# Node stage of a graph layer: steps of 1024 nodes in place of 512, with new PSUM shares and engine orders

## What was changed

The node stage goes from 98 steps of 512 nodes to 49 steps of 1024, with eight nodes on each partition and four gathers in each step. Most operations of the stage are twice as wide: 1024 elements on each partition where there were 512, 512 where there were 256; products whose result would not fit a PSUM bank are made in two halves. W1's transposed halves are no longer padded with zeros: each half is a product over its own 64 rows, rows 0 to 63 and rows 64 to 127. PSUM is shared anew (one buffer in place of two for the product with W2, two steps in place of four for the product with W1, two banks for the variance). The order of the operations in each engine's loop is new, and a step goes through its chain within 4 to 6 turns of the loop instead of 6 to 7 (VectorE, for example, from one turn ahead to four behind, before from 0 to 6 behind). The node tiles lie in buffers of the edge stage. The search for the rows of pairs follows the new numbering of nodes, with one short VectorE operation more, b2 is loaded once instead of four times and repeated by the product's reading pattern, and the zeroing of W1's tile goes.

The core of the diff follows; of the `nodes` functions the removed lines are left out, as they stand in the kernel above.

```diff
+K = 8
+NODES = P * K
+PAIRS = K // 2
...
-    NB = -(-N // GROUP)
-    NC = 2 * NB
+    NB = -(-N // NODES)
+    NC = PAIRS * NB
...
-        w1_t = sb("w1_t", [P, 2, P])
+        w1_t = sb("w1_t", [P, P])
...
+        pair_row = sb("pair_row", [P, NB, PAIRS], I32)
+        agg = quot[:, 0:4 * K * C].rearrange("p (r k c) -> p r k c", r=4, k=K)
+        x_in = rows_in[:, :, :, :, :, :].rearrange("p a t k h c -> p (a t k h c)").rearrange("p (r k c) -> p r k c", r=R, k=K)
+        o_sum = state[:, 0, 0:2 * K * C].rearrange("p (r k c) -> p r k c", r=2, k=K)
+        o_t = state[:, 0, 2 * K * C:4 * K * C].rearrange("p (r n) -> p r n", r=2)
+        sq = state[:, 1, 0:2 * NODES].rearrange("p (r h n) -> p r h n", r=2, h=2)
+        inv = state[:, 2, 0:2 * NODES].rearrange("p (r h n) -> p r h n", r=2, h=2)
+        h_n = same_bc[:, :, :].rearrange("p t n -> p (t n)").rearrange("p (r h n) -> p r h n", r=2, h=2)
+        z = work[:, 0:2].rearrange("p a s n -> p (a s n)").rearrange("p (r k c) -> p r k c", r=4, k=K)
+        z_sq = work[:, 3].rearrange("p s n -> p (s n)").rearrange("p (r k c) -> p r k c", r=2, k=K)
+        z_sum = sb("z_sum", [P, 2, K])
+        z_var = sb("z_var", [P, 2, K])
+        z_log = sb("z_log", [P, 2, K])
+        z_inv = sb("z_inv", [P, 2, K])
+        res = row_out[:, :, :, :, :, :].rearrange("p s k h w c -> p (s k h w c)").rearrange("p (r k c) -> p r k c", r=4, k=K)
...
-        ot_ps = psum[:, 0, 0:2 * P]
-        h_ps = psum[:, 1:5, :].rearrange("p s (r n) -> p s r n", r=2)
-        var_ps = psum[:, 5, :]
-        y_ps = psum[:, 6:8, 0:G * C]
+        ot_ps = psum[:, 0, :]
+        h_ps = psum[:, 1:5, :].rearrange("p (s h) n -> p s h n", h=2)
+        var_ps = psum[:, 5:7, :]
+        y_ps = psum[:, 7, :]
...
-                for q in range(2):
+                for q in range(PAIRS):
...
-            then(v.memset(w1_t[:, :, :], 0.0))
             for half in range(2):
                 rows = slice(half * C, half * C + C)
-                then(v.tensor_copy(w1_t[rows, half, :], w_ps[rows, 0:P]), last=False)
+                then(v.tensor_copy(w1_t[rows, :], w_ps[rows, 0:P]), last=False)
...
             def nodes(slot):
+                s = slot.step(-2)
+                if s:
+                    dve.wait_ge(hinv_made, s.j + 1)
+                    wait(dve, y_made, s.j - 1)
+                    v.scalar_tensor_tensor(h_n[:, s.slot % 2], h_ps[:, s.slot % 2], b1_c[:, 0:1], inv[:, s.slot % 2],
+                                           ALU.add, ALU.mult).then_inc(h_scaled, 1)
+                s = slot.step(-4)
+                if s:
+                    dve.wait_ge(z_squared, s.j + 1)
+                    wait(dve, zlog_made, s.j - 1)
+                    v.tensor_reduce(z_var[:, s.slot % 2, :], z_sq[:, s.slot % 2], AX_X, ALU.add).then_inc(zvar_made, 1)
                 s = slot.step(-3)
                 if s:
...
                     dve.wait_ge(y_made, s.j + 1)
...
+                    v.tensor_tensor(z[:, s.slot % 4], y_ps.rearrange("p (k c) -> p k c", k=K),
                                     x_in[:, s.slot], ALU.add).then_inc(z_made, 1)
                     dve.wait_ge(z_made, s.j + 1)
                     v.tensor_reduce(z_sum[:, s.slot % 2, :], z[:, s.slot % 4], AX_X, ALU.add).then_inc(z_summed, 1)
                     dve.wait_ge(z_summed, s.j + 1)
                     v.scalar_tensor_tensor(z[:, s.slot % 4], z_sum[:, s.slot % 2, :].rearrange(
...
+                        "p (k a) -> p k a", a=1).broadcast_to((P, K, C)), -1.0 / C, z[:, s.slot % 4],
                         ALU.mult, ALU.add).then_inc(z_centered, 1)
...
+                s = slot.step(-4)
                 if s:
                     dve.wait_ge(zinv_made, s.j + 1)
...
                     if not t.known or t.j >= 0:
                         dve.wait_ge(out_stored[t.slot], 16 * t.turn + 16)
                     v.tensor_tensor(res[:, s.slot % 4], z[:, s.slot % 4], z_inv[:, s.slot % 2, :].rearrange(
...
+                        "p (k a) -> p k a", a=1).broadcast_to((P, K, C)), ALU.mult).then_inc(normed, 1)
+                s = slot.step(1)
+                if s:
+                    dve.wait_ge(agg_here[s.slot], 16 * PAIRS * s.turn + 16 * PAIRS)
+                    dve.wait_ge(x_here[s.slot], 16 * s.turn + 16)
+                    wait(dve, o_turned, s.j - 1)
+                    v.tensor_tensor(o_sum[:, s.slot % 2], agg[:, s.slot % 4], x_in[:, s.slot], ALU.add).then_inc(o_summed, 1)
+            pipeline(dve, nodes, NB, R, 1, 4, back=4 + 4)
...
             def nodes(slot):
...
                 s = slot.step(0)
                 if s:
                     pe.wait_ge(o_summed, s.j + 1)
                     wait(pe, o_copied, s.j)
...
+                    for q in range(PAIRS):
                         ins = t.transpose(ot_ps[:, q * P:(q + 1) * P],
                                           o_sum[:, s.slot % 2, 2 * q:2 * q + 2, :].rearrange("p k c -> p (k c)"), ident[:, :])
                     ins.then_inc(o_turned, 1)
...
+                s = slot.step(-3)
+                if s:
+                    wait(pe, z_made, s.j)
+                    t.matmul(y_ps, ones_b[:, :], b2_part[:, :].rearrange("p (a c) -> p a c", a=1).broadcast_to((3, K, C)),
+                             start=True, stop=False, skip_group_check=True)
+                    pe.wait_ge(h_relu, s.j + 1)
+                    for k in range(K):
+                        ins = t.matmul(y_ps[:, k * C:(k + 1) * C], h_n[:, s.slot % 2, k % 2, k // 2 * P:(k // 2 + 1) * P],
+                                       w2_t[:, :], start=False, stop=(k == K - 1), skip_group_check=True)
+                    ins.then_inc(y_made, 1)
+                s = slot.step(-1)
+                if s:
+                    pe.wait_ge(sq_made, s.j + 1)
+                    wait(pe, hlog_made, s.j)
+                    for half in range(2):
+                        ins = t.matmul(var_ps[:, half, :], mean_w[:, :], sq[:, s.slot % 2, half, :], start=True, stop=True)
+                    ins.then_inc(var_made, 1)
+                s = slot.step(0)
+                if s:
+                    pe.wait_ge(o_copied, s.j + 1)
+                    wait(pe, h_scaled, s.j - 1)
+                    for half in range(2):
+                        ins = t.matmul(h_ps[:, s.slot % 2, half, :], w1_t[half * C:half * C + C, :],
+                                       o_t[half * C:half * C + C, s.slot % 2, :], start=True, stop=True)
+                    ins.then_inc(h_made, 1)
+            pipeline(pe, nodes, NB, R, 0, 3)
...
             def nodes(slot):
...
+                s = slot.step(-1)
+                if s:
+                    act.wait_ge(h_made, s.j + 1)
+                    wait(act, var_made, s.j - 1)
+                    a.activation(sq[:, s.slot % 2], h_ps[:, s.slot % 2], ACT.Square, bias=b1_c[:, 0:1]).then_inc(sq_made, 1)
+                s = slot.step(0)
+                if s:
+                    act.wait_ge(o_turned, s.j + 1)
+                    wait(act, h_made, s.j - 1)
+                    a.activation(o_t[:, s.slot % 2], ot_ps, ACT.Copy).then_inc(o_copied, 1)
+                s = slot.step(-4)
                 if s:
                     act.wait_ge(z_centered, s.j + 1)
                     wait(act, zvar_made, s.j - 1)
                     a.activation(z_sq[:, s.slot % 2], z[:, s.slot % 4], ACT.Square).then_inc(z_squared, 1)
                 s = slot.step(-2)
                 if s:
...
+                    act.wait_ge(h_scaled, s.j + 1)
+                    hv = h_n[:, s.slot % 2].rearrange("p h n -> p (h n)")
+                    a.activation(hv, hv, ACT.Relu, bias=vecs[:, 2:3], scale=vecs[:, 1:2]).then_inc(h_relu, 1)
+                s = slot.step(-4)
                 if s:
                     act.wait_ge(zvar_made, s.j + 1)
                     wait(act, normed, s.j - 1)
...
                                  scale=1.0 / C).then_inc(zlog_made, 1)
                     act.wait_ge(zlog_made, s.j + 1)
                     a.activation(z_inv[:, s.slot % 2, :], z_log[:, s.slot % 2, :], ACT.Exp, scale=-0.5).then_inc(zinv_made, 1)
...
+                s = slot.step(-1)
+                if s:
+                    act.wait_ge(var_made, s.j + 1)
+                    wait(act, h_scaled, s.j - 1)
+                    iv = inv[:, s.slot % 2]
+                    a.activation(iv, var_ps, ACT.Ln, bias=eps_col[:, 1:2]).then_inc(hlog_made, 1)
+                    act.wait_ge(hlog_made, s.j + 1)
+                    a.activation(iv, iv, ACT.Exp, scale=-0.5).then_inc(hinv_made, 1)
+            pipeline(act, nodes, NB, R, 0, 4)
```

More of the change, by code:

```diff
@@ L99, in gnn_resnorm @@
     MASKS = 6
-    SUMS_MADE = 7
-    BLOCKS_FOUND = 11
-    PAIRS_FOUND = 12
+    SUMS_MADE = 8
+    BLOCKS_FOUND = 12
+    PAIRS_FOUND = 13
     MERGED = 10
@@ L107, in gnn_resnorm @@
     MID = HALF
-    tail_nodes = (N - (NB - 1) * GROUP) // G
-    assert (N - (NB - 1) * GROUP) % G == 0
+    tail_nodes = (N - (NB - 1) * NODES) // K
```

(116 more changed lines are left out.)

46 lines of the change are left out of this document (7 added, 39 removed).

## The program it belongs to

```python
def reference(x, src, dst, edge_attr, W1, b1, g1, be1, W2, b2):       # x (50000, 64), 50000 edges sorted by dst
    msg = relu(x[src] + edge_attr) + 1e-7
    m = segment_max(msg, dst, num_segments=50000)
    m = where(isfinite(m), m, 0.0)
    e = exp(msg - m[dst])
    alpha = e / segment_sum(e, dst, 50000)[dst]
    out = segment_sum(alpha * msg, dst, 50000) + x
    h = out @ W1.T + b1                        # W1 (128, 64)
    h = relu(layer_norm(h, eps=1e-5) * g1 + be1)
    y = h @ W2.T + b2                          # W2 (64, 128)
    return layer_norm(x + y, eps=1e-5)         # (50000, 64), over the last axis
```

## Where the time went without the edit

| What | Value |
|---|---|
| time, median of 3 runs | 933.88 us (930.64 to 935.62) |
| the profiled execution: its time, its span | 930.95 us, 929.2 us |
| busy over the span: PE, DVE, ACT, POOL | 80%, 78%, 76%, 63% |
| busy from 600 to 900 us (300 us inside the node stage): PE, DVE, ACT, POOL | 291.25, 250.46, 292.53, 160.56 us |
| mean granted TensorE clock, share of full speed: 20 to 540 us, 540 to 580 us, 600 to 900 us | 0.84, 0.56, 1.00 |
| first sum of the node stage (L822) starts | 569.14 us |

### Profiler output for the unedited kernel

How to read it: one execution, slowest core, us unless ns; L and a number is a source line. 1 busy time by engine, 2 the same in 40 slices (tenths; PEclk the granted TensorE clock), 3 DMA queues, 4 the chain that set the end, 5 groups by cost and what they waited for, 6 DMA issues and landing times.

```text
span 929.2 us, 15402 instructions
## 1 busy us (share of the span) xinstructions
PE 740.7 (80%) x3602; PEld 515.6 (55%) x3602; DVE 724.0 (78%) x1254; ACT 709.2 (76%) x1570; POOL 588.8 (63%) x602
## 2 busy tenths in 40 slices
PE   1488878777787778877788733999999999999996
PEld 1355655445555556555555512666666666666664
DVE  5699878877788777887778761888888888888887
ACT  0588767776677766777667432999999999999997
POOL 7777777777777777777777305655555555555540
PEclk9999887888887888887788756999999999999998
DMA  6335344434344334543343232333433334444431
GB/s 107 49 83 127 93 92 104 116 92 94 93 116 104 92 92 94 118 102 92 92 96 94 62 90 59 111 114 110 111 110 111 110 110 112 108 114 107 114 92 50
DMA packets 157188, 91.43 MB, mean 98 GB/s; under 512 B 71338, under 2 KB 147748, under 8 KB 157156
## 3 DMA queue, kind: packets, MB, share of 16 engines
q1 hardware_dynamic: 131890, 64.54, 25.2%
q0 software_dynamic: 18880, 25.73, 14.0%
q10 hardware_dynamic: 6392, 0.90, 0.7%
HBM read 52.31 MB, written 38.79 MB: 98 GB/s over the span
## 4 chain that ended last, share of the span: by engine, by line
POOL 33%; ACT 23%; issue 19%; DVE 7%; PE 5%; DMA 2%; ACTq 0%; DVEq 0%; POOLq 0%; SPq 0%
POOL x_src L494 33%; ACT below L1091 7%; ACT e_msg L1073 6%; DVE row_out L846 3%; ACT z_sq L1078 3%; ACT o_t L1096 2%; PE psum L962 2%; ACT z_log L1101 2%; ACT e_exp L1084 1%; PE psum L917 1%; PE psum L919 1%; DMA seg_rows<-mrg,cut_at 1%; DVE state L735 1%; DMA x_src<-in_x_dram,src_idx 1%; PE psum L970 1%
## 5 line engine op out<-in xcount | busy, mean ns | idle before, releaser
L494 POOL DMA_INDIRECT x_src<-in_x_dram,src_idx x368 | 372.6, 1013 | 112.1 <-issue 110.6
L517 POOL DMA_INDIRECT log_d<-seg_rows,pair_row x196 | 186.5, 952 | 154.6 <-DVE o_sum L822 107.6
L1048 ACT ACTIVATE row_out<-psum,eps_col 128x1024 f32<-128x1024 f32 x49 | 54.6, 1114 | 139.0 <-PE psum L925 138.9
L917 PE MATMUL psum<-ident,attr 128*128 128x128 f32 x392 | 114.2, 388 | 40.0 <-DMA x_src<-in_x_dram,src_idx 39.7
L1057 ACT ACTIVATE off_p<-node_ids,minus_p 128x128 bf16<-128x128 bf16 x392 | 119.2, 389 | 26.1 <-DVE mid_int L612 26.0
L703 DVE TENSOR_TENSOR_SCAN state<-same_bc,state,psum 128x512 f32<-128x512 f32 x49 | 62.8, 1281 | 92.6 <-PE psum L919 92.4
L962 PE MATMUL psum<-below,mean_w 128*128 128x512 f32 x196 | 110.7, 647 | 10.9 <-ACT below L1091 4.7
L917 PEld LDWEIGHTS psum<-ident,attr 128*128 128x128 f32 x392 | 91.0, 286 | 49.6 <-issue 29.0
L813 DVE SCALAR_TENSOR_TENSOR e_msg<-psum,b_c,e_exp 128x512 f32<-128x512 f32 x98 | 73.6, 751 | 51.4 <-ACT e_exp L1086 51.0
L954 PE MATMUL psum<-w_t,e_msg 128*128 128x64 f32 x784 | 108.3, 281 | 1.7 <-ACT e_msg L1073 1.7
L919 PE MATMUL psum<-ident,x_src 128*128 128x128 f32 x392 | 108.6, 374 | 0.0
(11 more groups left out here) (173 smaller groups left out, 1465.0 us busy)
## 6 DMA issues: line engine op xcount, KB each, us to landing
seg_rows<-row_out SPq DMA_DIRECT2D x98, 256.0 KB, 2.7
x_src<-in_x_dram SPq DMA_DIRECT2D x97, 128.0 KB
out_dram<-row_out SPq DMA_DIRECT2D x97, 128.0 KB, 1.8
attr<-in_edge_attr_dram SPq DMA_DIRECT2D x91, 128.0 KB, 2.4
x_src<-in_x_dram,src_idx POOLq DMA_INDIRECT x368
log_d<-seg_rows,pair_row POOLq DMA_INDIRECT x196, 2.6
attr<-in_edge_attr_dram ACTq DMA_DIRECT2D x6, 128.0 KB, 6.2
x_src<-in_x_dram,src_slot POOLq DMA_INDIRECT x24
```

What stands on the lines that cost most here:

```text
L494: nc.gpsimd.indirect_dma_start(out=x_src[:, slot, k, half, :], out_offset=None, in_=x, in_offset=bass.IndirectOffsetOnAxis(ap=which, axis= ...
L517: nc.gpsimd.indirect_dma_start(out=agg[:, j % 4, 2 * q:2 * q + 2, :].rearrange("p k c -> p (k c)"), out_offset=None, in_=seg_rows[0:NO_ROW ...
L917: t.matmul(msg_ps[:, s.slot % 2, k * P:(k + 1) * P], attr[:, s.slot, k].rearrange("p h c -> p (h c)"), ident[:, :], start=True, stop=False)
```

## Measured

New time over old: 1.0153, so slower.

The changed kernel took 945.32 us (median of 4 runs, 945.0 to 948.96) where the kernel before took 934.41 us: a ratio of 1.0153 with a 95% interval from 1.0124 to 1.0182. It is slower by 1.5%. The profiled execution took 945.0 us with a span of 943.2 us, 14.0 us longer than the span before.

The account below looks back on a forecast made before the run. ScalarE was taken to set the node step before, the two-step loop the new one at 6.7 us; 49 steps save 49 x 0.33 = 16 us, filling and draining give back about 5 us: 923 us, between 902 and 946.

Parts of the forecast that it names:

- filling and draining: Node stage's start and end: four gathers before the first sum and wider operations behind the last step give back about 5 us.
- What bounds the stage before: Node stage before the change: ScalarE sets the step of 3.52 us per 512 nodes, with TensorE nearly as full.
- ScalarE's saving from wider operations: ScalarE in the node stage: double-width operations lose their fixed parts, saving about 1.2 us of the 7.04 us old period.
- ScalarE's bound: Node stage: ScalarE alone would need some 5.9 us for each step of 1024 nodes.
- The loop over two steps: Node stage: the new orders close a loop through ScalarE, VectorE and TensorE, 13.4 us, or 6.7 us per step.
- TensorE's rows: TensorE's measured times used in the loop, among them 2.2 us for W2's products and 1.9 us for the variance.
- the strongest way to slower: Node stage: TensorE idles in the loop, its clock falls towards 0.8, step 7.2 us, kernel 946 us; chance of slower 0.27.
- W1's halves: TensorE in the node stage: W1's products, halved if both array halves run together, lie beside the loop.

## Looking back

### Why the prediction was wrong

**The main cause.** The change brought a dependence loop in which TensorE waits in each round, and its granted clock then fell to half again and again. At full clock a step of 1024 nodes takes 6.49 us against 7.09 us for two steps before, worth some 29 us over 48 steps; with the falls the mean was 7.09 us, and nothing was left to pay for a longer filling and draining of 17.5 us. The kernel ended 1.5% slower (ratio 1.0153, 1.0124 to 1.0182). That the clock cost this is shown twice: four useless transposes in TensorE's gap kept it at 1.00 and gave a ratio to the kernel before of 0.9817 (0.9794 to 0.984), and W1 padded with zeros again, more work on TensorE, gave 0.9853 (0.9829 to 0.9877). In both, the stretch from the first to the last step was 30 us shorter than in the change.

**The sum, term by term.** The prediction took 16 us off for the steps and added 5 us for filling and draining. Counted from the first square of h to the last, the steps saved 3.5 us in the profiles, and filling and draining, ahead of it and behind it, cost 17.5 us, so each term was out by 12.5 us. With the transposes holding the clock the same stretch took 310.50 us against 343.87 us before, 33.4 us less, which pays for both.

**What bounds the stage before: right enough, as read from the trace.** The prediction had ScalarE set the step and TensorE nearly as full; from 600 to 900 us they were busy for 292.53 and 291.25 of 300 us. With the gap of the loop gone (the next sum of inputs earlier) the new step is TensorE's sum of 5.67 us, with ScalarE busy for 98.9% of the time, so there the two have changed places.

**ScalarE's saving from wider operations: right as a mechanism, not needed in the sum.** 1024 elements took 1.06 to 1.24 us in the four wide operations. ScalarE's bound was put at 5.9 us; it is at or under 5.67 us, the step at which the kernel ran when TensorE set it.

**The loop over two steps: right, and slightly oversized.** The prediction named ScalarE up to z's square, VectorE's turn to the next sum, TensorE's transposes, W2 and variance, and ScalarE's logarithm and exponential, at 13.4 us for two steps. The chain of the kernel after runs through these in this order, and at full clock two steps take 13.0 us. Moving the next sum of inputs forward in VectorE's turn broke it: 5.67 us for each step, and a ratio to the kernel before of 0.9407 (0.9382 to 0.9432). Nothing else was changed in that run, so the place of this one operation cost the change 7% of the time, in waits and in clock together: some 30 us of clock, by the two runs above, and the rest the step of 6.49 us in place of 5.67 us.

**The step that failed: TensorE's rows were taken at the clock of the kernel before.** The sum used 1.9 us for the variance and 2.2 us for the product with W2, as measured while TensorE was 97% busy at 1.00. The loop of the forecast leaves TensorE waiting, and in the run it waited about 0.7 us of 6.5 us even in good steps and up to 1.55 us in others. Where the clock was half, the variance took 3.3 to 3.7 us instead of 1.94 us, and as it lies on the loop, the step grew with it. The prediction did name this as the strongest way to slower, with a chance of 0.27, and the mechanism came. That its 946 us met the measured 945.32 us is luck: it had steps of 7.2 us and 5 us of filling and draining, and the run had 7.09 us and 17.5 us. Of the 13 falls of the clock between the first and the last step, 11 came right behind a wait of 1.18 to 1.55 us ahead of the transposes, and two behind waits of 0.75 and 0.82 us, such as other steps had without a fall; why those two came is not shown. The Trainium skill, TensorE: Matmul & The Clock Gate, section HAM oscillation, describes a kernel whose wait for data throttles TensorE anew in each round of a loop. The trace agrees that falls come again and again in a loop with waits; its waits of 0.60 to 1.55 us are shorter than the 3 to 5 us there, and not every round has a fall.

**W1's halves: right in place, not followed up.** The prediction put W1's products, halved, beside the loop. That they run together was right, 1.13 us for four passes of 512 columns at full clock, and so was their place. But being off the loop they did not save time; they took away the work that had kept TensorE busy. Padded again they cost 0.7 us more in each step, the step at full clock stayed at 6.5 us, and the kernel was faster by 3%.

**Filling and draining: mis-sized, 5 us forecast and 17.5 us measured.** The first square came 5.9 us later. From the last square to the issue of the last store there were 6.8 us more, with operations twice as wide on the way and the last product with W2 at half clock (3.67 us instead of 2.00 us). The last store itself took 4.8 us more to the end of the span. That one was not foreseen: the last step now has 848 nodes on 106 partitions, and its 212 KB moved at 16 to 57 GB/s where the 256 KB before them moved at over 300. Cut into 96 and 10 partitions, it took 2.7 us in place of 7.0 us. The Trainium skill, DMA: Bandwidth & Descriptors, section Why a DMA increments its semaphore by 16 and not by 1, says that a transfer uses the largest number of engines up to 16 that divides its outer size on both sides: 2 for 106 and 16 for 96. The trace agrees: from 938 to 942 us, with the uncut store alone in flight, the mean busy share of the 16 DMA engines was 0.13, about two of 16.

What the later first square is made of was only read from traces. The first gather waited 8.59 us behind the merge instead of 6.51 us, and four gathers lie ahead of the first sum instead of two; neither was tried alone.

### What to carry to other kernels

Before summing rows of TensorE for a new schedule, ask whether the schedule leaves TensorE waiting: the rows hold for the clock at which they were taken, and a saving on TensorE beside the chain can cost more than it gives, as here by 3%. When a step is wider, look for the one operation whose place in an engine's turn closes a loop over several steps, and move that first; here it was worth 7%. Check the size of the last, partial transfer as well: its number of partitions can make it take two and a half times as long.

### What the runs showed of the hardware

With waits of TensorE of 0.60 to 1.55 us in its steps the granted clock fell to 0.50 for pieces of 3.4 and 6.8 us, while stretches of 55 and 61 us, with waits of 0.60 to 0.96 us, passed at 1.00. With four plain transposes of a constant, 0.66 us in each step, added behind W1's products, the clock stayed at 1.00 for 317 us. The record of the clock lagged the products by some 10 us: a variance that began at 698.44 us took 3.30 us instead of 1.94 us, and the record has the half clock from 708.32 us. Two products of 64 rows each in different halves of the array took 1.13 us where two of 128 rows took 1.94 us, all with 512 columns in fp32. A store of 212 KB over 106 partitions took 7.0 us from its issue to the end of the span, and cut into 96 and 10 partitions 2.7 us.
